# Softmax denominators of an attention layer: f32 matmuls, or bf16 matmuls of three exact parts, five visits later

## The chip, the cores and the metric

The kernel runs on the 8 cores of one Trainium2 chip, without communication between them. Each core computes 1024 of the 8192 output rows: cores 0 to 3 the first batch, cores 4 to 7 the second. The metric is the device time of the slowest core in microseconds. Only VectorE, ScalarE, TensorE, GpSimd and the DMA queues of SyncE and GpSimd are used. In the views they are called DVE, ACT, PE (PEld for its weight loads), POOL and SP.

## The reference, cut to what matters

```python
x = x + attn(layernorm(x))      # x is (2, 4096, 2048) f32
x = x + ffn(layernorm(x))
# attn: q, k, v = x @ W + b; 32 heads of width 64
scores  = einsum('bdsh,bdth->bdst', q, k) / sqrt(32)
weights = softmax(scores, axis=-1)          # = exp(s - bound) / denominator
feats   = einsum('bdst,bdth->bdsh', weights, v)
attn    = feats @ Wo + bo
# ffn: silu(x @ Wg) * (x @ Wu) @ Wd, weights (int - 128) * scale, hidden 5632
```

The denominator of a query is the sum of the exponentials of its scores over the 4096 keys.

## The kernel before, in words

**Stages.** First all 4096 rows of the batch are normalised and turned into `lnxT`. Then 16 head pairs `p` are worked off. Last come the output projection, the second layernorm and the feed-forward layer. The change is in the second of these stages.

**Passes and visits.** For one head pair `p` and one half `h` of the core's 1024 queries (512 of them) the kernel makes a pass `ps = 2p + h`, 32 passes in all. A pass has 12 visits `j = 0` to `11`, 384 visits `V` in all. A visit takes two or three blocks of 128 keys: `NB = [3, 3, 2, 2, 3, 3, 3, 2, 2, 3, 3, 3]`. Visits 2, 3, 7 and 8 have two blocks; below they are called light.

**TensorE in a visit** (the loop over VISITS in `tensor`, from L636 on): wait for the exponentials of the visit before (`s_xb`); scores of this visit, for head A into banks 0 to 2 (L646) and for head B into banks 3 to 5 (L648); exponentials times values of the visit before, both heads in bank 6, A in partitions 0 to 63 (L601), B in partitions 64 to 127 (L603); in some visits extra work; then a piece of the projection of the next head pair's q, k or v in bank 7 (L546), 16 matmuls in most visits and 8 in visits 2, 3, 7, 8, 10 and 11. Matmuls at L646 and L648 use different rows of the array, those at L601 and L603 different columns, and the trace shows them two by two at the same time. The extra work is: the denominators in visit 2 (L611, L612), and a norm unit (L555, four matmuls with the squares of the next keys or queries, bank 5) in visits 2 and 7 of a pass with h = 0 and in visit 2 of a pass with h = 1 (`UNIT_AT`).

**ScalarE in a visit**: copy a finished projection out of bank 7 (L832), then the exponentials of head A and of head B (L871), which write `ptA` and `ptB`, two buffers each. The exponentials of visit V wait until VectorE has added those of visit V - 2 (`v_sm`). In visit 0 it also copies bank 6 to `avs` (L855). In visit 2 it takes the reciprocal of the denominators of the pass before, as Ln (L846) and Exp (L848), into `rden`.

**VectorE in a visit**: adds `ptA` and `ptB` to `acc`, which has three slots of 512 columns for each head, in f32 (L1103), or in visit 0 copies them there (L1100). In visit 0, ahead of that, it sums the three slots of the pass before into `tot`, 1024 columns of f32 (L1050, L1052). In visit 4, ahead of its adds, `feature` multiplies `avs` by `rden` into `ft` (L1066). Two visits with h = 0 and one with h = 1 start with a maximum of a norm unit (L1006), which TensorE awaits (`v_n`) in visits 4 and 9.

**Where a denominator goes.** `tot` holds for each of 128 partitions a partial sum. The sum over partitions is a matmul with a matrix of ones: `ones64` (f32) with `tot` (f32), 64 equal rows for each head, into bank 2. Bank 2 is the third score bank of head A, so it is free in light visits only: TensorE waits in visit 4 for the Ln (`s_ln`) before it writes scores there again.

**GpSimd** squares new keys and queries (L320), as soon as they are copied. **SyncE** issues in the order of its program: transposing DMAs of new values (L446), the round trip of the norm bound through DRAM (L454, L456), and in visit 6 the store of `ft` (L480).

The lines touched by the change: 97 to 103 (helpers), 142 to 188 (buffers), `pool` at L296, `sync` at L476, `denominators` at L607, the waits at L638 and L655 of the visit loop of `tensor`, the call of `reciprocals` at L875, and `feature`'s call at L1090.

```python
if j == 4 and V > 12:
    t.wait_ge(s_ln, V // 12)
if j in (4, 9) and UNITS[V]:
    t.wait_ge(v_n, UNITS[V])
```

Of the kernel before, what the change touches and what calls it, by code (L numbers as in the profile page):

```python
# [8 lines left out]
BF16 = mybir.dt.bfloat16  # L9
# [7 lines left out]
NP = 16  # L17
# [79 lines left out]
assert _o == 16  # L97


def scored(p, block):  # L100

    j = max(i for i in range(12) if B0[i] <= block)
    return (2 * p + 1) * 12 + j + 1


def build():
# [26 lines left out]
    def alloc(name, shape, dtype, at=None):  # L133
        a = off[0] if at is None else at
        t = nc.alloc_sbuf_tensor_at(name, shape, dtype, offset=a)
        if at is None:
            per = mybir.dt.size(dtype)
            for s in shape[1:]:
                per *= s
            off[0] = a + ((per + 31) // 32) * 32  # L140
        return t

    identb = alloc("identb", [128, 128], BF16)
    ones64 = alloc("ones64", [128, 64], F32)
    ones32 = alloc("ones32", [128, 32], BF16)
    bqr = alloc("bqr", [128, 16], F32)
    bqs = alloc("bqs", [128, 16], F32)
    bks = alloc("bks", [128, 16], F32)
# [35 lines left out]
    vt.append(alloc("vt2", [128, 512], BF16, at=T + 32768))  # L184
    ft = [alloc("ft0", [128, 512], BF16, at=T + 34816), alloc("ft1", [128, 512], BF16, at=T + 35840)]
    nbc = alloc("nbc", [128, 256], F32, at=T + 36864)
    assert T + 37888 <= 229344

    xst = [alloc("xst%d" % i, [128, D], F32, at=T + 8192 * i) for i in range(4)]
# [45 lines left out]
    def sem(name):  # L235
# [14 lines left out]
    t_sa, t_sb, s_xa, s_xb, t_av = sem("t_sa"), sem("t_sb"), sem("s_xa"), sem("s_xb"), sem("t_av")  # L250
    v_sm, v_tot, t_dn, s_avs, s_ln, s_rd = (sem("v_sm"), sem("v_tot"), sem("t_dn"), sem("s_avs"),
                                            sem("s_ln"), sem("s_rd"))
    v_ft, d_ft = sem("v_ft"), [sem("d_ft0"), sem("d_ft1")]

    d_wc, d_res, d_fl, d_wo, d_bo, g_bo = (sem("d_wc"), [sem("d_res%d" % i) for i in range(8)],
# [38 lines left out]
        return (v_pr, r + 1) if r < NA else (s_pr, r + 1 - NA)  # L294

    def pool(g):  # L296
        for tile, val in ((identb[:, :], 0.0), (ones64[:, :], 1.0), (ones32[:, :], 0.0), (epst[:, :], EPS),
                          (n128[:, :], -128.0), (nmax[:, :], 0.0)):
            g.memset(tile, val).then_inc(g_set, 1)
        g.wait_ge(g_set, 6)  # L300
        g.affine_select(out=identb[:, :], in_=identb[:, :], compare_op=ALU.not_equal, fill=1.0, base=0,
                        pattern=[[-1, 128]], channel_multiplier=1).then_inc(g_set, 1)
        g.wait_ge(g_set, 7)
        g.memset(ones32[0:64, 0:16], 1.0).then_inc(g_set, 1)
        g.wait_ge(g_set, 8)
        g.memset(ones32[64:128, 16:32], 1.0).then_inc(g_set, 1)
        g.dma_start(out=wkb[:, :], in_=wk[0][:, :]).then_inc(d_wk, 16)
        g.dma_start(out=wvb[:, :], in_=wv[0][:, :]).then_inc(d_wv, 16)
# [121 lines left out]
    def sync(e):  # L430
# [38 lines left out]
        for V, (p, h, j) in enumerate(VISITS):  # L469
            r = ends(V - 1)  # L470
            if r is not None and RING[r][0] == "v":
                values(RING[r])
            if h == 1 and j == 4 and p < NP - 1:
                bound(p + 1)
            ps = V // 12
            if j == 6 and ps:  # L476
                q = ps - 1
                e.wait_ge(v_ft, ps)
                if q // 2 < NP - 1:
                    e.dma_start(out=featsD[q // 2][:, (q % 2) * 512:(q % 2 + 1) * 512],  # L480
                                in_=ft[q % 2][:, :]).then_inc(d_ft[q % 2], 16)
            if p == NP - 2 and h == 1 and j == 5:

                e.wait_ge(t_pr, MADE[-1])
                e.wait_ge(d_wc, 16 * 16)
                e.dma_start(out=wob[0][:, :], in_=woD[0].rearrange("r c x -> r (c x)")).then_inc(d_wo[0], 16)
            if p == NP - 2 and h == 1 and j == 7:
                e.wait_ge(d_ft[0], 16 * 15)
                for q in range(NP - 1):
                    e.dma_start(out=featsT[:, q * TO:q * TO + 512], in_=featsD[q][:, 0:512]).then_inc(d_fl[0], 16)  # L490
                for i in range(4):
                    e.dma_start(out=res[:, i * D:(i + 1) * D], in_=xb[i * 128:(i + 1) * 128, :]).then_inc(d_res[i], 16)
            if p == NP - 1 and h == 0:
                if j == 0:
                    e.wait_ge(d_ft[1], 16 * 14)
                    for q in range(NP - 2):
                        e.dma_start(out=featsT[:, q * TO + 512:(q + 1) * TO],
                                    in_=featsD[q][:, 512:1024]).then_inc(d_fl[1], 16)
                if j == 7:
                    e.wait_ge(d_ft[1], 16 * 15)  # L500
                    q = NP - 2
                    e.dma_start(out=featsT[:, q * TO + 512:(q + 1) * TO], in_=featsD[q][:, 512:1024]).then_inc(d_fl[2], 16)
                    for i in range(4, 8):
                        e.dma_start(out=res[:, i * D:(i + 1) * D], in_=xb[i * 128:(i + 1) * 128, :]).then_inc(d_res[i], 16)

                    e.dma_start(out=wol[:, :], in_=woD[0][:, 7, 1024:2048]).then_inc(d_wo[1], 16)

                    for c in (0, 8):
                        e.dma_start(out=wob[1][:, c * TO:(c + 4) * TO], in_=woD[1][:, c // 2:c // 2 + 2, :].rearrange(
                            "r c x -> r (c x)")).then_inc(d_wo[1], 16)  # L510
# [29 lines left out]
    def tensor(t):  # L540
# [15 lines left out]
                             sq[:, i * 512:(i + 1) * 512], start=True, stop=True)  # L556
            k.then_inc(done, 1)

        t.wait_ge(g_set, 9)
        r = 0  # L560
        squares = {2: 2, 0: 6, 1: 10}
        for n in range(33):
# [42 lines left out]
            k.then_inc(t_av, 1)  # L605

        def denominators(ps):  # L607
            t.wait_ge(v_tot, 2 * ps + 2)
            if ps:
                t.wait_ge(s_ln, ps)  # L610
            t.matmul(PSA[0:64, 1024:1536], ones64[:, :], tot[:, 0:512], start=True, stop=True)  # L611
            t.matmul(PSA[64:128, 1024:1536], ones64[:, :], tot[:, 512:1024], start=True, stop=True).then_inc(t_dn, 1)  # L612

# [20 lines left out]
        for V, (p, h, j) in enumerate(VISITS):  # L634

            if V:  # L636
                t.wait_ge(s_xb, V)
            if j == 4 and V > 12:  # L638
                t.wait_ge(s_ln, V // 12)
            if j in (4, 9) and UNITS[V]:  # L640
                t.wait_ge(v_n, UNITS[V])
            if h == 0 and j == 0 and p:
                t.wait_ge(*copied(("q", p, 1)))
            for s in range(NB[j]):
                b = B0[j] + s
                ka = t.matmul(bkf(s), kc[p % 2][0:64, b * 128:(b + 1) * 128],  # L646
                              qc[p % 2][0:64, h * 512:(h + 1) * 512], start=True, stop=True)
                kb = t.matmul(bkf(3 + s), kc[p % 2][64:128, b * 128:(b + 1) * 128],  # L648
                              qc[p % 2][64:128, h * 512:(h + 1) * 512], start=True, stop=True)
                if s == NB[j] - 1:  # L650
                    ka.then_inc(t_sa, 1)
                    kb.then_inc(t_sb, 1)
            if V:
                weighted(V - 1)
            if j == 2 and V > 12:  # L655
                denominators(V // 12 - 1)
            u = unit_in(V)
            if u is not None:
                t.wait_ge(g_sq, 10 * (p + 1) + {0: 4, 1: 8, 2: 10}[u])
                unit(p + 1, u, 5, t_n)  # L660
            if PIECES[V]:
                r, m0, m1 = PIECES[V]
                if m0 == 0:
                    t.wait_ge(*copied(RING[r - 1]))
                    t.wait_ge(*loaded(RING[r][0], RING[r][1]))
                group(r, m0, m1, 7)
            if V in OUTS:
                out_part(*OUTS[V])
# [113 lines left out]
                    k.then_inc(t_dw, 1)  # L782

    def scalar(s):
        s.wait_ge(g_set, 9)

        def scale_and_shift(n, stats, done):

# [69 lines left out]
        for V, (p, h, j) in enumerate(VISITS):  # L858
            if h == 0 and j == 0:
                s.wait_ge(v_bd, p + 1)  # L860
            r = ends(V - 1)
            if r is not None:
                out_of(r)
            if V >= 2:

                s.wait_ge(t_av, V - 1)
                s.wait_ge(v_sm, 2 * (V - 1))
            w = NB[j] * 512
            for half, (t_s, s_x, pt, bank) in enumerate(((t_sa, s_xa, ptA, 0), (t_sb, s_xb, ptB, 3))):
                s.wait_ge(t_s, V + 1)  # L870
                s.activation(out=pt[V % 2][:, 0:w], in_=PSA[:, bank * 512:bank * 512 + w], func=AF.Exp,  # L871
                             bias=biasP[p % 2][:, half:half + 1], scale=1.0).then_inc(s_x, 1)
            if j == 0 and V:
                features(V // 12 - 1)
            if j == 2 and V > 12:  # L875
                reciprocals(V // 12 - 1)
            if h == 1 and j == 8 and p < NP - 1:
                bound(p + 1)
# [86 lines left out]
    def vector(v):  # L965
# [79 lines left out]
        def total(ps):  # L1045
# [5 lines left out]
            v.wait_ge(v_tot, 2 * ps + 1)  # L1051
            v.tensor_tensor(out=tot2, in0=tot2, in1=acc3[:, :, 2, :], op=ALU.add).then_inc(v_tot, 1)  # L1052

        def feature(ps):

            p, h = ps // 2, ps % 2
# [19 lines left out]
        for V, (p, h, j) in enumerate(VISITS):  # L1076
# [10 lines left out]
                product(p + 1)  # L1087
            if h == 1 and j == 9 and p < NP - 1:
                negative(p + 1)
            if j == 4 and V > 12:  # L1090
                feature(V // 12 - 1)
            w = NB[j] * 512
            for half, (s_x, pt) in enumerate(((s_xa, ptA), (s_xb, ptB))):
# [183 lines left out]
```

## Time and profile before

| What | us |
|---|---|
| Median of 2 runs | 3073.67 (2853.71 and 3293.63) |
| The profiled execution, its own time | 2840.71 |
| Its span, slowest core (core 2) | 2839.2 |
| Spans of the other cores | 2830.1 to 2836.8 |

The span is the time from the first to the last instruction of the slowest core; 1.5 us of the execution's time lie around it. The 16 head pairs take from about 177 us to 1888 us of the span. The granted TensorE clock of all cores has a mean of 0.979 to 0.981 of full speed. A row of a view names an instruction's engine, line, what it writes and reads, and its shape; idle time of the engine just before it stands in brackets with what ended it.

### The profile page before, as it was taken

The numbers are of one execution on the slowest core, as the hardware profiler recorded it, in microseconds if no ns is written. First come the engines' busy times: TensorE is split into PE (matmuls) and PEld (weight loads), VectorE is DVE, ScalarE is ACT, GpSimd is POOL, SyncE is SP. The second block draws the span as 40 slices with busy tenths as digits, with TensorE's granted clock in tenths as the row PEclk, the third lists the DMA queues.
The fourth block names the chain that finished last, engine by engine and source line by source line (L and its number), as shares of the span: only waits on it lengthen the run. The fifth ranks groups of instructions, "written<-read, shape, count | busy, mean of one in ns | idle before, by whom it ended". The sixth has DMA issues, their size and how long they took to land.

```text
span 2839.2 us, 41566 instructions; the slowest of 8 cores (2830.1 to 2839.2 us)
## 1 busy us (share of the span) xinstructions
PE 2635.4 (93%) x13921; PEld 1066.7 (38%) x14016; DVE 1961.7 (69%) x1935; ACT 1789.5 (63%) x1810; POOL 456.4 (16%) x421
## 2 busy tenths in 40 slices
PE   4889999999999999999999996687999999999998
PEld 3433333333333333333333331224444444444443
DVE  5848878888787887888888786967677767741111
ACT  4647777777777777777777775446555566643420
POOL 3531111120120120111111111403000000001100
PEclk9999999999999999999999997889999999999999
DMA  8912212212212221221221217313544444468840
GB/s 247 276 23 40 38 25 40 38 27 38 47 24 31 47 35 25 44 35 27 43 34 25 44 21 188 110 53 115 97 86 85 85 89 89 90 148 155 151 111 30
DMA packets 128863, 210.15 MB, mean 74 GB/s; under 512 B 78480, under 2 KB 88208, under 8 KB 121616
## 3 DMA queue, kind: packets, MB, share of 16 engines
q0 software_dynamic: 28512, 104.87, 21.4%
q1 hardware_dynamic: 100144, 102.61, 14.3%
q8 instruction: 119, 1.95, 0.3%
q14 instruction: 88, 0.72, 0.1%
HBM read 272.70 MB, written 29.11 MB: 106 GB/s over the span
## 4 chain that ended last, share of the span: by engine, by line
PE 80%; issue 6%; ACT 5%; DVE 5%; DMA 3%; POOL 1%; SPq 1%; DVEq 0%; ACTq 0%; POOLq 0%
PE PSA L546 30%; PE PSA L723 18%; PE PSA L778 10%; PE PSA L646 9%; PE PSA L601 7%; ACT ptB L871 3%; DVE acc L1103 2%; PE PSA L698 2%; DMA xst<-xb 1%; PE PSA L628 1%; PE PSA L611 1%; ACT ptA L871 1%; DMA normD<-nmax 1%; PE PSA L570 1%; DMA featsD<-ft 1%
## 5 line engine op out<-in xcount | busy, mean ns | idle before, releaser
L1103 DVE TENSOR_TENSOR acc<-acc,ptA 128x1536 f32<-128x1536 f32 (+1 forms) x352 | 586.8, 1667 | 298.3 <-ACT ptA L871 296.1
L871 ACT ACTIVATE ptA<-PSA,biasP 128x1536 bf16<-128x1536 f32 (+1 forms) x384 | 536.8, 1398 | 205.0 <-PE PSA L646 195.8
L1103 DVE TENSOR_TENSOR acc<-acc,ptB 128x1536 f32<-128x1536 f32 (+1 forms) x352 | 599.8, 1704 | 0.1
L871 ACT ACTIVATE ptB<-PSA,biasP 128x1536 bf16<-128x1536 f32 (+1 forms) x384 | 534.7, 1393 | 0.0
L546 PE MATMUL PSA<-lnxT,wvb 128*128 128x512 bf16 x2048 | 472.0, 380 | 0.0
L546 PE MATMUL PSA<-lnxT,wkb 128*128 128x512 bf16 x1920 | 446.4, 384 | 2.2 <-ACT lnxT L804 2.2
L646 PE MATMUL PSA<-qc,kc 64*128 64x512 bf16 x1024 | 290.6, 384 | 78.8 <-ACT ptB L871 66.4
L778 PE MATMUL PSA<-wdb,gu 128*128 128x512 bf16 x1380 | 303.2, 379 | 3.6 <-DVE gu L1148 1.6
L601 PE MATMUL PSA<-ptA,vc 128*64 128x512 bf16 x1024 | 299.5, 395 | 1.8 <-ACT ptB L871 1.8
L603 PE MATMUL PSA<-ptB,vc 128*64 128x512 bf16 x1024 | 299.5, 395 | 0.0
L648 PE MATMUL PSA<-qc,kc 64*128 64x512 bf16 x1024 | 292.6, 387 | 0.0
L546 PEld LDWEIGHTS PSA<-lnxT,wvb 128*128 128x128 bf16 x2048 | 186.5, 98 | 263.6 <-issue 62.4
L546 PEld LDWEIGHTS PSA<-lnxT,wkb 128*128 128x128 bf16 x1920 | 177.6, 99 | 256.9 <-issue 68.8
L723 PE MATMUL PSA<-xS,wS 128*128 128x512 bf16 x1034 | 241.0, 380 | 1.2
L320 POOL TENSOR_TENSOR sq<-kc 128x512 bf16<-128x512 bf16 x128 | 169.8, 1341 | 308.0 <-ACT kc L832 253.8
L885 ACT ACTIVATE wr<-wr,n 128x1024 bf16<-128x1024 bf16 x176 | 199.0, 1144 | 13.8 <-DMA wr<-wu 13.8
L1218 DVE TENSOR_TENSOR tmp<-PSA,sdb 128x512 f32<-128x512 f32 x32 | 22.1, 692 | 262.2 <-PE PSA L778 259.3
L778 PEld LDWEIGHTS PSA<-wdb,gu 128*128 128x128 bf16 x1408 | 137.5, 98 | 169.1 <-issue 3.9
L1138 DVE TENSOR_TENSOR wS<-wr 128x1024 bf16<-128x1024 bf16 x220 | 136.2, 685 | 87.4 <-ACT wr L885 87.4
L646 PEld LDWEIGHTS PSA<-qc,kc 64*128 64x128 bf16 x1024 | 69.2, 94 | 280.4 <-issue 252.7
L963 ACT ACTIVATE wdb<-wdb,n 128x2048 bf16<-128x2048 bf16 x44 | 87.8, 2001 | 127.2 <-DMA wdb<-wd 127.2
L723 PE MATMUL PSA<-xS,wr 128*128 128x512 bf16 x689 | 159.5, 382 | 8.6 <-DVE xS L1115 7.7
(110 smaller groups left out, 2681.9 us busy)
## 6 DMA issues: line engine op xcount, KB each, us to landing
xst<-xb SPq DMA_DIRECT2D x32, 1024.0 KB, 7.4
wr<-wg POOLq DMA_DIRECT2D x44, 512.0 KB, 6.9
wr<-wu POOLq DMA_DIRECT2D x44, 512.0 KB, 6.7
wdb<-wd POOLq DMA_DIRECT2D x44, 512.0 KB, 6.4
wvb<-wv POOLq DMA_DIRECT2D x16, 512.0 KB, 6.2
wqb<-wq POOLq DMA_DIRECT2D x16, 512.0 KB, 7.4
woD<-wo POOLq DMA_DIRECT2D x16, 512.0 KB, 9.5
res<-xb SPq DMA_DIRECT2D x8, 1024.0 KB, 11.8
```

Source lines behind the costliest of these rows:

```text
L320: g.tensor_tensor(out=sq[:, i * 512:(i + 1) * 512], in0=src[:, c0:c0 + 512], in1=src[:, c0:c0 + 512], op=ALU.mult).then_inc(g_sq, 1)
L546: i = t.matmul(bkf(bank), w[:, m * 128:(m + 1) * 128], lnx[:, 4 * tg:4 * tg + 4, m * 128:(m + 1) * 128], start=(m == 0), stop=(m == 15))
L601: t.matmul(PSA[0:64, 3072:3584], vc[p % 2][:, b * 128:b * 128 + 64], ptA[V % 2][:, s * 512:(s + 1) * 512], start=(b == 0), stop=(b == 31))
L603: k = t.matmul(PSA[64:128, 3072:3584], vc[p % 2][:, b * 128 + 64:(b + 1) * 128], ptB[V % 2][:, s * 512:(s + 1) * 512], start=(b == 0), sto ...
L646: ka = t.matmul(bkf(s), kc[p % 2][0:64, b * 128:(b + 1) * 128], qc[p % 2][0:64, h * 512:(h + 1) * 512], start=True, stop=True)
L648: kb = t.matmul(bkf(3 + s), kc[p % 2][64:128, b * 128:(b + 1) * 128], qc[p % 2][64:128, h * 512:(h + 1) * 512], start=True, stop=True)
L723: k = t.matmul(bkf(bank), w[:, f * 128:(f + 1) * 128], x[:, f * 512:(f + 1) * 512], start=(start and f == 0), stop=(stop and f == 7), skip ...
L778: k = t.matmul(bkf(tt), gu[:, hc * TO + tt * 128:hc * TO + (tt + 1) * 128], wdb[fb % 2][:, i * D + h * 512:i * D + (h + 1) * 512], start=( ...
L871: s.activation(out=pt[V % 2][:, 0:w], in_=PSA[:, bank * 512:bank * 512 + w], func=AF.Exp, bias=biasP[p % 2][:, half:half + 1], scale=1.0). ...
L885: s.activation(out=wr[q % 3][:, 1024 * i:1024 * (i + 1)], in_=wr[q % 3][:, 1024 * i:1024 * (i + 1)], func=AF.Identity, bias=n128[:, :], sc ...
L1103: v.tensor_tensor(out=dst, in0=dst, in1=src, op=ALU.add).then_inc(v_sm, 1)
L1138: v.tensor_tensor(out=ws[:, 1024 * i:1024 * (i + 1)], in0=w[:, x], in1=w[:, y], op=op).then_inc(v_ws, 1)
```

## The change

In passes 0 to 26 (`parted`), VectorE takes `tot` apart into three bf16 tiles: `t_hi` is `tot` rounded to bf16, `t_mid` the rest rounded to bf16, and `t_lo` what is left then. Their sum is `tot`. TensorE sums them over partitions with three bf16 matmuls for each head, one after the other into the same half of bank 2. VectorE's four new instructions stand ahead of the adds in visits 1 (two), 4 and 5. Denominators and reciprocals move from visit 2 to 7, the wait for the Ln and `feature` from visit 4 to 9, and the store of `ft` from visit 6 to 11 (`place`). `t_hi` lies over `rden`, `t_mid` over the two tiles of `ft`, and `t_lo` over the first half of `tot`. So the first part waits for the `feature` before, and the second for the two latest stores of `ft`. Passes 27 to 31 stay as they were.

```diff
+def parted(ps):
+    return ps < 2 * NP - 5
+def place(ps):
+    return (7, 9, 11) if parted(ps) else (2, 4, 6)
...
+    onesb = alloc("onesb", [128, 64], BF16)
...
+    t_hi = alloc("t_hi", [128, 1024], BF16, at=T + 30720)
+    t_mid = alloc("t_mid", [128, 1024], BF16, at=T + 34816)
+    t_lo = alloc("t_lo", [128, 1024], BF16, at=T + 24576)
...
-            if j == 6 and ps:
+            if ps and j == place(ps - 1)[2]:
                 q = ps - 1
                 e.wait_ge(v_ft, ps)
...
         def denominators(ps):
-            t.wait_ge(v_tot, 2 * ps + 2)
             if ps:
                 t.wait_ge(s_ln, ps)
+            if parted(ps):
+                t.wait_ge(v_spl, 4 * ps + 4)
+                for i, part in enumerate((t_hi, t_mid, t_lo)):
+                    t.matmul(PSA[0:64, 1024:1536], onesb[:, :], part[:, 0:512], start=(i == 0), stop=(i == 2))
+                    k = t.matmul(PSA[64:128, 1024:1536], onesb[:, :], part[:, 512:1024], start=(i == 0), stop=(i == 2))
+                k.then_inc(t_dn, 1)
+                return
+            t.wait_ge(v_tot, 2 * ps + 2)
...
-            if j == 4 and V > 12:
+            if V > 12 and j == place(V // 12 - 1)[1]:
                 t.wait_ge(s_ln, V // 12)
...
-            if j == 2 and V > 12:
+            if V > 12 and j == place(V // 12 - 1)[0]:
                 denominators(V // 12 - 1)
...
-            if j == 2 and V > 12:
+            if V > 12 and j == place(V // 12 - 1)[0]:
                 reciprocals(V // 12 - 1)
...
+        def part(ps, j):
+            if j == 1:
+                if ps:
+                    v.wait_ge(v_ft, ps)
+                v.wait_ge(v_tot, 2 * ps + 2)
+                v.tensor_copy(out=t_hi[:, :], in_=tot[:, :]).then_inc(v_spl, 1)
+                v.wait_ge(v_spl, 4 * ps + 1)
+                v.tensor_tensor(out=tot[:, :], in0=tot[:, :], in1=t_hi[:, :], op=ALU.subtract).then_inc(v_spl, 1)
+            elif j == 4:
+                if ps:
+                    v.wait_ge(d_ft[0], 16 * ((ps + 1) // 2))
+                if ps >= 2:
+                    v.wait_ge(d_ft[1], 16 * (ps // 2))
+                v.wait_ge(v_spl, 4 * ps + 2)
+                v.tensor_copy(out=t_mid[:, :], in_=tot[:, :]).then_inc(v_spl, 1)
+            else:
+                v.wait_ge(v_spl, 4 * ps + 3)
+                v.tensor_tensor(out=t_lo[:, :], in0=tot[:, :], in1=t_mid[:, :], op=ALU.subtract).then_inc(v_spl, 1)
...
+            if V > 12 and parted(V // 12 - 1) and j in (1, 4, 5):
+                part(V // 12 - 1, j)
-            if j == 4 and V > 12:
+            if V > 12 and j == place(V // 12 - 1)[1]:
                 feature(V // 12 - 1)
```

Besides, GpSimd fills one more constant tile at the start (`onesb`, 64 columns of bf16), and all counts of `g_set` rise by one.

## Rows read from the trace of the kernel before

**Rows 1.** The page: busy time and count of each engine; the chain that ended last

```profile
PE 2635.4 (93%) x13921; PEld 1066.7 (38%) x14016; DVE 1961.7 (69%) x1935; ACT 1789.5 (63%) x1810; POOL 456.4 (16%) x421
...
PE 80%; issue 6%; ACT 5%; DVE 5%; DMA 3%; POOL 1%; SPq 1%; DVEq 0%; ACTq 0%; POOLq 0%
```

**Rows 2.** Busy us (count) of PE, PEld, DVE, ACT, POOL; clock; DMA share, GB/s

```profile
1121.30:1173.70 52.40, 50.69 (x284) 18.51 (x285) 43.48 (x31) 39.60 (x37) 11.06 (x9) 1.00 0.25 44
...
391.20:1643.20 1252.00, 1212.68 (x6744) 442.73 (x6744) 1008.34 (x745) 955.75 (x889) 193.00 (x168) 1.00 0.22 35
```

**Rows 3.** Instruction groups of TensorE, 391.2 to 1643.2 us (24 passes)

```profile
L646 PE MATMUL PSA<-qc,kc 64*128 64x512 bf16 x768 | 213.6, 378 | 39.3 <-ACT ptB L871 30.2 <-issue 4.6 <-DVE nmax L1006 3.5
...
L611 PE MATMUL PSA<-tot,ones 128*64 128x512 f32 x48 | 24.5, 592 | 0.0
```

**Rows 4.** Timeline, visit 2 of pass 18 (h = 0): TensorE, then ScalarE's reciprocals

```profile
1132.48 0.38 PE L601 MATMUL PSA<-ptA,vc 128*64 128x512 bf16 x1
...
1132.70 0.59 PE L611 MATMUL PSA<-tot,ones 128*64 128x512 f32 x1
...
1133.13 0.59 PE L611 MATMUL PSA<-tot,ones 128*64 128x512 f32 x1
...
1133.65 0.40 PE L555 MATMUL PSA<-sq,ones 128*32 128x512 bf16 x4
...
1134.29 0.61 ACT L846 ACTIVATE rden<-PSA 128x512 f32<-128x512 f32 x1
...
1134.99 0.63 ACT L848 ACTIVATE rden<-rden 128x512 f32<-128x512 f32 x1
```

**Rows 5.** Timeline, visits 7 and 8 of the same pass, to the start of visit 9

```profile
1155.03 0.38 PE L601 MATMUL PSA<-ptA,vc 128*64 128x512 bf16 x1
...
1155.34 0.40 PE L555 MATMUL PSA<-sq,ones 128*32 128x512 bf16 x4
...
1159.21 1.11 ACT L871 ACTIVATE ptB<-PSA,biasP 128x1024 bf16<-128x1024 f32 x1
...
1160.81 0.37 PE L646 MATMUL PSA<-qc,kc 64*128 64x512 bf16 x1 [0.31 <-DVE nmax L1006]
```

**Rows 6.** Timeline, visits 7 and 8 of pass 17 (h = 1), to the start of visit 9

```profile
1102.09 0.39 PE L646 MATMUL PSA<-qc,kc 64*128 64x512 bf16 x1
...
1103.89 1.12 ACT L871 ACTIVATE ptB<-PSA,biasP 128x1024 bf16<-128x1024 f32 x1
...
1105.22 0.39 PE L646 MATMUL PSA<-qc,kc 64*128 64x512 bf16 x1
...
1105.92 1.11 ACT L871 ACTIVATE ptA<-PSA,biasP 128x1024 bf16<-128x1024 f32 x1 [0.92 <-PE PSA L646]
...
1106.94 1.11 ACT L871 ACTIVATE ptB<-PSA,biasP 128x1024 bf16<-128x1024 f32 x1
...
1108.30 0.37 PE L646 MATMUL PSA<-qc,kc 64*128 64x512 bf16 x1
```

**Rows 7.** Timeline, end of visit 3 of pass 18, and start of visit 4

```profile
1137.53 1.11 ACT L871 ACTIVATE ptB<-PSA,biasP 128x1024 bf16<-128x1024 f32 x1
...
1139.00 0.37 PE L646 MATMUL PSA<-qc,kc 64*128 64x512 bf16 x1 [0.19 <-issue]
```

**Rows 8.** Timeline of VectorE, pass 18, visits 0 to 2, with one of GpSimd's squares

```profile
1124.67 1.23 DVE L1052 TENSOR_TENSOR tot<-tot,acc 128x1024 f32<-128x1024 f32 x1
...
1126.88 0.95 DVE L1100 CAST acc<-ptB 128x1536 f32<-128x1536 bf16 x1
1129.04 1.76 DVE L1103 TENSOR_TENSOR acc<-acc,ptA 128x1536 f32<-128x1536 f32 x1 [1.21 <-ACT ptA L871]
...
1134.29 1.41 POOL L320 TENSOR_TENSOR sq<-kc 128x512 bf16<-128x512 bf16 x1 [1.58 <-PE PSA L555]
...
1134.72 2.06 DVE L1103 TENSOR_TENSOR acc<-acc,ptB 128x1024 f32<-128x1024 f32 x1
```

**Rows 9.** Stores of `ft`, all 30: from issue to landing

```profile
DMA to landing us min/median/max: 1.9/3.8/15.0
```

More of the change, by code:

```diff
@@ L252, in build @@
                                             sem("s_ln"), sem("s_rd"))
+    v_spl = sem("v_spl")
     v_ft, d_ft = sem("v_ft"), [sem("d_ft0"), sem("d_ft1")]
@@ L296, in pool @@
     def pool(g):
-        for tile, val in ((identb[:, :], 0.0), (ones64[:, :], 1.0), (ones32[:, :], 0.0), (epst[:, :], EPS),
+        for tile, val in ((identb[:, :], 0.0), (ones64[:, :], 1.0), (ones32[:, :], 0.0), (onesb[:, :], 1.0), (epst[:, :], EPS),
                           (n128[:, :], -128.0), (nmax[:, :], 0.0)):
             g.memset(tile, val).then_inc(g_set, 1)
-        g.wait_ge(g_set, 6)
+        g.wait_ge(g_set, 7)
         g.affine_select(out=identb[:, :], in_=identb[:, :], compare_op=ALU.not_equal, fill=1.0, base=0,
                         pattern=[[-1, 128]], channel_multiplier=1).then_inc(g_set, 1)
-        g.wait_ge(g_set, 7)
+        g.wait_ge(g_set, 8)
         g.memset(ones32[0:64, 0:16], 1.0).then_inc(g_set, 1)
-        g.wait_ge(g_set, 8)
+        g.wait_ge(g_set, 9)
         g.memset(ones32[64:128, 16:32], 1.0).then_inc(g_set, 1)
@@ L557, in unit @@
             k.then_inc(done, 1)
-        t.wait_ge(g_set, 9)
+        t.wait_ge(g_set, 10)
         r = 0
@@ L784, in scalar @@
     def scalar(s):
-        s.wait_ge(g_set, 9)
+        s.wait_ge(g_set, 10)
         def scale_and_shift(n, stats, done):
```

## The prediction

> **What bounds the kernel now.** The first view is the page. TensorE is busy 93% of the span, and the chain that ended last is TensorE for 80% [rows 1]. The reader is to see that time comes off mainly where TensorE's own work gets shorter. A mean over stages does not say this of one visit, so the second view is busy time by stretch: in the 24 steady passes TensorE is busy 1212.7 of 1252 us at full clock, VectorE 1008.3 (81%), ScalarE 955.8 (76%) [rows 2]. The third view, instruction groups of that stretch, tells what the other 39 us are: 39.3 us of idle time before the first scores of a visit, 30.2 of them until the second exponential of the visit before [rows 3]. So the loop is bound by TensorE in most visits, and in a few by the round scores, exponentials, scores. The last view, the timeline, is read visit by visit, since the change shortens one visit and lengthens another.
>
> **The f32 sums removed from visit 2.** From the last product with values to the norm unit are 1133.65 - 1132.48 = 1.17 us with the denominators between [rows 4], and 1155.34 - 1155.03 = 0.31 us without them [rows 5]. The two f32 matmuls, which run beside each other, cost 0.86 us of TensorE. The trace shows each as two records, 0.43 us apart. Without them visit 2 has the work of visit 7 with h = 1, 3.13 us, and a norm unit on top, while the round of exponentials sets the end of a light visit at 3.08 us (1105.22 to 1108.30 [rows 6]). So TensorE keeps the end and all 0.86 us count.
>
> **The bf16 sums added to visit 7.** Three pairs, each a matmul for head A and one for head B on the same columns of the array as the products with values. From the last of those to whatever follows on the same columns it is 0.22 us [rows 4], and 0.86 / 4 = 0.215 us is a pass of 512 columns. So 3 x 0.215 = 0.65 us. The lower end is this too, as 512 columns can't be streamed faster in any row here. The upper end is the 0.43 us between the two records of an f32 pair [rows 4], if the weight loads of these small matrices don't hide: 1.29 us. I take 0.65, since the products with values load two 64-column matrices for each pair as well and hide them.
>
> **Visit 7 with h = 1** has no norm unit and lasts 1105.22 - 1102.09 = 3.13 us, and its second exponential ends at 1105.01, 0.21 us before the next scores [rows 6]. It is bound by TensorE, if narrowly, so 0.65 us are added in full.
>
> **The wait for the Ln moves from visit 4 to 9.** It is not late in either, but it is one more wait in front of the scores of a visit that ScalarE's round has held up. In visit 4 three waits stand there (`s_xb`, `s_ln`, `v_n`), and the scores start 1139.00 - 1138.64 = 0.36 us behind the end of the exponential [rows 7]. In visit 9 there are two, and it is 1108.30 - 1108.05 = 0.25 us [rows 6]. One wait is 0.11 us: visit 3 becomes 0.11 shorter and visit 8 with h = 1 0.11 longer. With h = 0 visit 9 starts 0.49 us behind the exponential (1159.21 + 1.11 to 1160.81), because it waits for VectorE's maximum, idle 0.31 us [rows 5]. Visit 7 will be 0.65 us longer, which makes the maximum early, and 0.36 us remain: 0.13 us less. Ends for these small terms are nothing and double.
>
> **ScalarE's reciprocals in visit 7.** Ln and Exp take 1134.99 + 0.63 - 1134.29 = 1.33 us [rows 4]. Put behind the exponentials of visit 7 with h = 1, they end at about 1105.01 + 1.33 - 0.12 = 1106.2 (the 0.12 is the overlap that rows 4's Ln has with the exponential before it). The next exponential starts at 1105.92 before and 0.65 us later after, 1106.57. They fit, with 0.35 us to spare. Their input is ready: in visit 2 the f32 records end at 1133.72, 0.57 us before Ln starts [rows 4], and three bf16 pairs start at the same place of a visit and are 0.21 us shorter. With h = 0 visit 7 is longer and the margin wider. So nothing. Without that cover it costs up to 1.33 us a pass.
>
> **VectorE's four instructions.** Two subtractions of 1024 f32 columns, 1.23 us each by `tot`'s own sum [rows 8]. Two casts of 1024 columns: the cast of 1536 takes 0.95 us [rows 8], 0.64 us for 1024; the upper end is 1.23, as a sum of f32. I take 0.65, because the cast is the same kind of operation. That is 3.8 us a pass, 4.9 at the upper end, with some 0.1 us for each wait of VectorE for itself. In the pass with the most VectorE work 52.40 - 43.48 = 8.9 us are idle [rows 2]. Visit 1: the casts of visit 0 end at 1127.83 and the first add starts at 1129.04; the two new ones take 2.1 us (2.7 at most), so the add starts 0.9 to 1.5 us late. The exponentials that need its buffer are those of visit 3, at 1136.5 (1.0 before the second one [rows 7]), or 1135.7 with visit 2 shortened. The adds now end near 1132.5, after the change near 1134: margin 1.7 us at least. Visit 4: the second cast takes the place of `feature`. Visit 5: 1.3 us more, ahead of adds whose buffer is needed two visits later, as above. What was queued behind all these are adds and, in the pass with h = 0, the maxima, none of them late. So all four are worth nothing. The VectorE page of the Trainium skill ("VectorE: DVE Perf Modes", tier table) gives the cast of f32 in SBUF twice the rate of an f32 sum; an estimate from its figure for 2048 columns is 0.7 us, and if instead only single rate were had, the sum would stay the same, by the margins above.
>
> **Stores of `ft`.** The second part, in visit 4, waits for stores issued in visit 11 before. SyncE comes by there in program order, with no transposing DMA issued in that visit. From visit 11 to visit 4 are five visits, some 21 us by the mean of 1252.0 / 288 = 4.35 us a visit [rows 2], and the slowest of 30 stores landed after 15.0 us [rows 9]. Nothing, and if it failed, the adds of visit 4 have the margin of those above before anyone waits. `part` in visit 1 waits for a `feature` of a visit long past. The constant tile at the start lies beside the first loads: nothing.
>
> **The sum.** h = 0: -0.86 + 0.65 - 0.11 - 0.13 = -0.45 us; h = 1: -0.86 + 0.65 - 0.11 + 0.11 = -0.21 us. Denominators of passes 0 to 26 are taken in passes 1 to 27, 14 of h = 1 and 13 of h = 0: 13 x 0.45 + 14 x 0.21 = 8.8 us. The profiled execution's own time is 2840.7 us (span 2839.2 and 1.5 around it), so 2840.7 - 8.8 = 2831.9 us, 0.3% less. The median shown, 3073.7, is the mean of two runs far apart, 2853.7 and 3293.6. I forecast against the profiled time, and the lower of the two lies 13 us above it, which widens my range upwards.
>
> **Rivals.**
> - *Nothing comes of it.* The bf16 pairs cost more than they stream, say 0.86 us in all, and the small terms cancel: 2840.7. For it: six more weight loads and a sum of only 8.8 us. Against it: the spacing of 0.22 us [rows 4].
> - *The bf16 pairs cost 1.29 us.* Then 27 x 0.64 = 17.3 us go back: 2831.9 + 17.3 = 2849.2, slower than before. This decides from 0.33 us a pair. Against it: a product with values is followed on its columns after 0.22 us.
> - *ScalarE's pair doesn't fit in visit 7.* If Ln starts later than 0.35 us behind the exponentials, the rest pushes the exponentials of visit 8, a visit that their round bounds. In full, 27 x 1.33 = 35.9 us: 2867.8. Half of that is likelier, 2849.9. The times in rows 6 speak against it, but the margin is small.
> - *VectorE falls behind.* Beside a square of GpSimd an add of 1024 takes 2.06 us in place of 1.23 [rows 8]. If each new operation met a square and had to wait for one of 1.41 us in full, the pass with h = 0 would have 3.8 + 4 x 1.41 = 9.4 us more for 8.9 - 0.45 of idle time, 1.0 over; with one more add 0.83 longer in each of the two light visits that the shift moves beside a square, 2.6 over. 13 x 2.6 = 34 us: 2831.9 + 34 = 2865.9. The page "SBUF — State Buffer" of the Trainium skill (SBUF: two separate sides) has such a rule, an exclusive lock for a whole instruction between the two engines. Against it: in the timeline squares run in visits 2 to 4 and 7 with h = 0 and beside few of the new operations.
> - All of them stay within 2%.
>
> **How the numbers follow.** My forecast 0.60, nothing 0.17, dear pairs 0.08, ScalarE 0.07, VectorE 0.05, and 0.03 for what I don't see. The predicted time is the likeliest's, 2831.9. The range reaches from 2816 (all small terms doubled, and one run's scatter) to 2862: it holds the forecast with the scatter of the runs shown, nothing, dear pairs and half of ScalarE's case. 2% of the time is 57 us, about what a measurement of this kernel can tell from no change. No case reaches it alone: faster by over 2% 0.01, slower by over 2% 0.03, within 0.96.
>
> **What would show it.** Right: visit 2 from score to score 0.86 us shorter, visit 7 0.65 longer (3.8 with h = 1); three pairs 0.215 us apart; TensorE's idle time before scores down from 39 us in 24 passes by some 4; casts of 0.65 us; no exponential that waits for an add; two passes 0.66 us shorter than the 104.3 us (1252.0 / 12 [rows 2]) of now. Wrong: pairs 0.43 apart, the exponential of visit 8 right behind the Exp without idle time, TensorE idle in visit 2, or VectorE waiting for a landing.

## The result, and the profile after

The changed kernel takes 2833.9 us (median of 27 runs) and the kernel before 2841.9 (median of 26). The ratio is 0.9976, with a 95% interval from 0.9969 to 0.9983: 6.8 us less, 4.8 to 8.8. In some executions the cores of one die, or of both, show a lower granted clock and take longer: the two medians hold them too, the ratios and their intervals do not, and in the trace of experiment 1, where cores 0 to 3 were so, core 4 is read. The forecast was 8.8 us less and a time of 2831.9. So the time lies inside the range, and the gain is smaller than forecast: the 8.8 us stand at the upper end of the measured interval. The profiled execution took 2835.6 us, with a span of 2834.0.

The stretch of 24 steady passes, by the page's engines and granted clock as in [rows 2], and the group of the first scores of a visit in it (idle time and what ended it stand last), as in [rows 3]:

```profile
389.60:1637.50 1247.90, 1207.53 (x6794) 444.14 (x6796) 1089.35 (x841) 955.95 (x889) 209.95 (x168) 1.00 0.23 35
```

```profile
L669 PE MATMUL PSA<-qc,kc 64*128 64x512 bf16 x769 | 214.0, 378 | 41.1 <-ACT ptB L894 31.3 <-issue 5.0 <-DVE nmax L1029 3.9
```

The stretch is 4.1 us shorter (1252.0 before). TensorE is busy 5.2 us less, VectorE 81 us more (1089.4 for 1008.3), ScalarE the same. Idle time of TensorE rose from 39.3 (1252.0 - 1212.7) to 40.4 us (1247.9 - 1207.5). The group's 41.1 us hold 0.7 more: it counts the first scores at both ends of the window (x769 for x768 before), and the idle time ahead of the first of them lies outside. I had expected the idle time to fall by some 4: that is the first sign of a step that went wrong.

Visit 7 of pass 18, timeline of the changed kernel, with the sums over partitions (L629), as in [rows 5] (each row of L629 has one of L630 beside it, for head B):

```profile
1150.64 0.38 PE L617 MATMUL PSA<-ptA,vc 128*64 128x512 bf16 x1
...
1150.86 0.38 PE L629 MATMUL PSA<-t_hi,onesb 128*64 128x512 bf16 x1
...
1151.07 0.38 PE L629 MATMUL PSA<-t_mid,onesb 128*64 128x512 bf16 x1
...
1151.29 0.38 PE L629 MATMUL PSA<-t_lo,onesb 128*64 128x512 bf16 x1
...
1151.60 0.40 PE L571 MATMUL PSA<-sq,ones 128*32 128x512 bf16 x4
```

The three pairs stand 0.21 to 0.22 us apart. From the last product with values to the norm unit are 0.96 us, where an empty place has 0.31 [rows 5], so the sums cost 0.65 us; in f32 they cost 0.86 [rows 4].

Visits 2 and 3 of the same pass, to the start of visit 4:

```profile
1127.84 0.39 PE L669 MATMUL PSA<-qc,kc 64*128 64x512 bf16 x1
...
1129.77 6.97 POOL L336 TENSOR_TENSOR sq<-kc 128x512 bf16<-128x512 bf16 x4 [0.73 <-PE PSA L571]
1129.92 1.97 DVE L1149 TENSOR_TENSOR acc<-acc,ptA 128x1024 f32<-128x1024 f32 x1 [0.48 <-ACT ptA L894]
1131.30 0.39 PE L669 MATMUL PSA<-qc,kc 64*128 64x512 bf16 x1
...
1131.81 2.06 DVE L1149 TENSOR_TENSOR acc<-acc,ptB 128x1024 f32<-128x1024 f32 x1
...
1133.02 1.11 ACT L894 ACTIVATE ptB<-PSA,biasP 128x1024 bf16<-128x1024 f32 x1
1133.79 0.68 DVE L1029 TENSOR_REDUCE nmax<-PSA 128x1 f32<-128x512 f32 x1
...
1134.62 0.37 PE L669 MATMUL PSA<-qc,kc 64*128 64x512 bf16 x1 [0.32 <-DVE nmax L1029]
```

Visit 2 lasts 1131.30 - 1127.84 = 3.46 us, for 4.33 before, as forecast. Visit 3 lasts 3.32 us. It had 3.18 before and I had forecast 3.07. Scores of visit 4 now wait for VectorE's maximum of the norm unit. In visit 2 that unit stands behind the products with values. GpSimd starts its squares as soon as the unit has read the old ones (1129.77), which falls on both adds of visit 2: 1.97 and 2.06 us in place of 1.23. The maximum stands behind them in VectorE's program. In the kernel before, where visit 2 of this pass began at 1131.49, VectorE had:

```profile
1133.58 1.23 DVE L1103 TENSOR_TENSOR acc<-acc,ptA 128x1024 f32<-128x1024 f32 x1 [1.11 <-ACT ptA L871]
...
1136.71 0.68 DVE L1006 TENSOR_REDUCE nmax<-PSA 128x1 f32<-128x512 f32 x1
```

There the squares started at 1134.29 [rows 8], behind the start of the first add, which kept its 1.23 us. The maximum ended at 1137.39, 1.25 us before the second exponential of visit 3 did (1138.64 [rows 7]). Now it ends at 1134.47, 0.34 us after that exponential (1134.13). Counted from the first scores of visit 2, the exponential ends 0.86 us earlier than before, and the maximum 0.73 us later, because without the f32 sums the squares come ahead of the first add. The two make the change of 1.59 us.

Visits 7 and 8 of pass 19 (h = 1), as in [rows 6], where ScalarE takes the reciprocals now:

```profile
1203.40 1.11 ACT L894 ACTIVATE ptB<-PSA,biasP 128x1024 bf16<-128x1024 f32 x1
1204.40 0.61 ACT L869 ACTIVATE rden<-PSA 128x512 f32<-128x512 f32 x1
1205.10 0.63 ACT L871 ACTIVATE rden<-rden 128x512 f32<-128x512 f32 x1
1205.39 0.39 PE L669 MATMUL PSA<-qc,kc 64*128 64x512 bf16 x1
...
1206.09 1.11 ACT L894 ACTIVATE ptA<-PSA,biasP 128x1024 bf16<-128x1024 f32 x1 [0.36 <-PE PSA L669]
```

Exp ends at 1205.73 (1205.10 + 0.63) and ScalarE still sits idle for 0.36 us, until the scores of visit 8. The forecast margin was 0.35.

VectorE around visit 1 and visits 4 and 5 of pass 18, as in [rows 8]:

```profile
1124.09 0.69 DVE L1084 CAST t_hi<-tot 128x1024 bf16<-128x1024 f32 x1
1124.88 1.22 DVE L1086 TENSOR_TENSOR tot<-tot,t_hi 128x1024 f32<-128x1024 f32 x1
1126.02 1.75 DVE L1149 TENSOR_TENSOR acc<-acc,ptA 128x1536 f32<-128x1536 f32 x1
...
1137.75 0.68 DVE L1093 CAST t_mid<-tot 128x1024 bf16<-128x1024 f32 x1
...
1141.69 1.21 DVE L1096 TENSOR_TENSOR t_lo<-tot,t_mid 128x1024 bf16<-128x1024 f32 x1
```

### The profile page after: what moved, and what is told of

Its sections match the earlier page's. It is cut to its first block, busy times and chain, and to the rows that moved or that the text cites. A ratio compares the mean times of both kernels' runs of the same rounds, so it can differ in the third digit from the quotient of the medians.

```text
span 2834.0 us, 42063 instructions; the slowest of 8 cores (2827.9 to 2834.0 us)
## 1 busy us (share of the span) xinstructions
PE 2633.8 (93%) x14070; PEld 1068.4 (38%) x14070; DVE 2051.7 (72%) x2043; ACT 1789.3 (63%) x1810; POOL 476.4 (17%) x422
## 4 chain that ended last, share of the span: by engine, by line
PE 79%; issue 6%; ACT 5%; DMA 4%; DVE 4%; POOL 1%; SPq 1%; DVEq 0%; ACTq 0%; POOLq 0%
PE PSA L562 29%; PE PSA L746 19%; PE PSA L801 11%; PE PSA L669 8%; PE PSA L617 7%; ACT ptB L894 4%; DVE acc L1149 2%; PE PSA L721 2%; PE PSA L651 1%; DMA xst<-xb 1%; ACT ptA L894 1%; DMA normD<-nmax 1%; DMA nbc<-normD 1%; DMA featsD<-ft 1%; PE PSA L629 1%
## 5 line engine op out<-in xcount | busy, mean ns | idle before, releaser
L1149 DVE TENSOR_TENSOR acc<-acc,ptA 128x1536 f32<-128x1536 f32 (+1 forms) x352 | 580.3, 1649 | 180.9 <-ACT ptA L894 180.1
L336 POOL TENSOR_TENSOR sq<-kc 128x512 bf16<-128x512 bf16 x128 | 182.0, 1436 | 301.9 <-ACT kc L855 258.6
```

The source lines that it names most:

```text
L336: g.tensor_tensor(out=sq[:, i * 512:(i + 1) * 512], in0=src[:, c0:c0 + 512], in1=src[:, c0:c0 + 512], op=ALU.mult).then_inc(g_sq, 1)
L1149: v.tensor_tensor(out=dst, in0=dst, in1=src, op=ALU.add).then_inc(v_sm, 1)
```

## The experiments

Each is measured against the kernel before on the same chip. Visit numbers are as above. A window of 24 steady passes is cut from each trace at the same starts of passes, so that the rest of the execution doesn't blur it; these rows stand at the end of the section. In all ten traces the visits other than 2, 3, 7, 8 and 11 keep their length within 0.1 us in the mean of the stretch.

**1. The move without the parts.** Denominators in f32 in visit 7 (wait for Ln in 9, store in 11); VectorE makes no parts.

```diff
-            if parted(ps):
+            if False:
...
-            if V > 12 and parted(V // 12 - 1) and j in (1, 4, 5):
+            if False:
```

> f32 denominators as before, but in visit 7 (wait for Ln in 9, store in 11), and no bf16 parts. Theory A (the gain is the shorter sums alone, 27 x 0.215 us; what the move gives back in one light visit it takes in the other): ratio 1.000, at most 0.001 off. Rival B (the move itself is what gains, since a light visit with h = 1 has TensorE idle beside it): 0.998 or less. Second question, visit 3 with h = 0, which got longer in the changed kernel (3.31 us for 3.18): theory C (visit 2 lost the 0.86 us that covered VectorE's maximum) says 3.31 here too; rival D (VectorE's two new instructions in visit 1 make the maximum late) says 3.07 to 3.10 here.

Measured: 1.0003 (0.9982 to 1.0025). Timeline of core 4, start of visit 4 of pass 18:

```profile
1137.28 0.39 PE L669 MATMUL PSA<-qc,kc 64*128 64x512 bf16 x1
...
1139.77 0.68 DVE L1029 TENSOR_REDUCE nmax<-PSA 128x1 f32<-128x512 f32 x1
...
1140.59 0.37 PE L669 MATMUL PSA<-qc,kc 64*128 64x512 bf16 x1 [0.32 <-DVE nmax L1029]
```

Visit 3 lasts 3.31 us here too, without any new instruction of VectorE. So it is theory C: the move uncovered the wait, not VectorE's parts. Rival D falls. And the move alone is worth nothing, theory A: the interval only just leaves out rival B's 0.998, but the steady stretch, 1252.9 us for 1252.0, is no shorter at all.

**2. Two of three parts.** The lowest part is left out of the sum; VectorE still makes it.

```diff
-                for i, part in enumerate((t_hi, t_mid, t_lo)):
+                for i, part in enumerate((t_hi, t_mid)):
...
-                    ... start=(i == 0), stop=(i == 2))
+                    ... start=(i == 0), stop=(i == 1))
```

> As the changed kernel, but TensorE sums only the first two parts; the lowest part is left out of the denominators (VectorE still makes it). Theory A (each bf16 pair costs TensorE its 0.215 us in full, since visit 7 is bound by TensorE): 27 x 0.215 = 5.8 us less than the changed kernel, ratio 0.9955 to 0.996 against before; visit 7 with h = 1 3.58 us for 3.79. Rival B (some of it is hidden by the round of exponentials or by ScalarE's Ln and Exp, which now stand in visit 7): less than 2 us below the changed kernel, 0.997.

Measured: 0.9963 (0.9947 to 0.9979), 0.0003 above theory A's range; the interval does not tell 0.9976 from 0.996. The steady stretch does: 5.1 us shorter than that of the changed kernel, 0.21 us for each of 24 sums, and visit 7 with h = 1 takes 3.57 us for 3.79. A pair costs the 0.21 us by which the pairs follow one another, and nothing of visit 7 is hidden. Theory A.

**3. All parts in visit 1, denominators in visit 2.**

```diff
-    return (7, 9, 11) if parted(ps) else (2, 4, 6)
+    return (2, 4, 6)
...
-            if V > 12 and parted(V // 12 - 1) and j in (1, 4, 5):
-                part(V // 12 - 1, j)
+            if V > 12 and parted(V // 12 - 1) and j == 1:
+                for k in (1, 4, 5):
+                    part(V // 12 - 1, k)
```

> All four of VectorE's new instructions in visit 1, denominators in visit 2 as before. VectorE ends the four some 4.2 us after its casts of visit 0, so the adds of visit 1 start 3.0 us late, but the parts are ready when TensorE comes to them. Theory A (the five visits are needed, because the maximum of visit 2's norm unit comes behind the late adds): visit 3 with h = 0 0.5 to 1.2 us longer, the pass with h = 1 0.2 us shorter than before, ratio 0.9995 to 1.004. Rival B (VectorE's margins are so wide that the place doesn't matter): 0.9975 to 0.998, as the changed kernel. Rival C (VectorE falls behind altogether, exponentials wait for adds in both passes): over 1.005.

Measured: 1.0030 (1.0016 to 1.0043), slower by 0.3%, clear of the noise. VectorE and the start of visit 4 in pass 18:

```profile
1132.97 0.69 DVE L1084 CAST t_hi<-tot 128x1024 bf16<-128x1024 f32 x1
...
1137.03 1.75 DVE L1150 TENSOR_TENSOR acc<-acc,ptA 128x1536 f32<-128x1536 f32 x1
...
1140.37 2.06 DVE L1150 TENSOR_TENSOR acc<-acc,ptA 128x1024 f32<-128x1024 f32 x1
1142.35 2.06 DVE L1150 TENSOR_TENSOR acc<-acc,ptB 128x1024 f32<-128x1024 f32 x1
1144.33 0.68 DVE L1029 TENSOR_REDUCE nmax<-PSA 128x1 f32<-128x512 f32 x1
```

```profile
1145.15 0.37 PE L669 MATMUL PSA<-qc,kc 64*128 64x512 bf16 x1 [1.33 <-DVE nmax L1029]
```

The parts themselves are ready in time: the last one at 1137.12, and TensorE starts its sums at 1137.92. But the adds start 4.06 us behind the first cast, VectorE has no idle time left until the maximum, and TensorE waits 1.33 us for it in the pass with h = 0. There visit 3 takes 4.32 us for 3.18; in the pass with h = 1 it keeps its 3.18. So the five visits are there for VectorE's maximum. Theory A, in the upper half of its range. Rival C falls: in the whole stretch two exponentials wait for an add, 2.1 us in all.

**4. The maximum in its own visit.** VectorE takes it between the adds of head A and head B of the unit's visit.

```diff
-            u = unit_in(V - 1) if V else None
-            if u is not None:
-                maxima(p + 1, u, 5, 3 * (p + 1) + u + 1, v_n)
...
             for half, (s_x, pt) in enumerate(((s_xa, ptA), (s_xb, ptB))):
+                u = unit_in(V)
+                if half == 1 and u is not None:
+                    maxima(p + 1, u, 5, 3 * (p + 1) + u + 1, v_n)
...
```

The call of `key_maximum`, not shown, moves with it.

> As the changed kernel, but VectorE takes the maximum of a norm unit between the two adds of the unit's own visit, not ahead of the adds of the next. Theory C (TensorE waits in visit 3 with h = 0 for this maximum): the visit goes from 3.31 to 3.07 to 3.10 us, 15 passes, some 3 us less than the changed kernel, ratio 0.9965 to 0.997. Rival E (the wait is for something else that ends at the same time, or the maximum waits for TensorE in the middle of the adds and these get late instead): no less than the changed kernel, 0.9975 or more.

Measured: 0.9965 (0.9952 to 0.9978). The group of first scores in the steady stretch:

```profile
L669 PE MATMUL PSA<-qc,kc 64*128 64x512 bf16 x769 | 214.0, 378 | 38.0 <-ACT ptB L894 31.2 <-issue 4.9
```

The wait for the maximum (3.9 us) is gone from the list, visit 3 with h = 0 takes 3.07 us, and the stretch is 3.0 us shorter, 0.25 us for each of 12 passes with h = 0. Theory C. The ratios' intervals overlap, so this rests on the stretch.

**5. Waits that are met early stand first.** TensorE's waits for the Ln, the maximum and the queries ahead of the wait for the exponentials.

```diff
-            if V:
-                t.wait_ge(s_xb, V)
             if V > 12 and j == place(V // 12 - 1)[1]:
                 t.wait_ge(s_ln, V // 12)
...
             if h == 0 and j == 0 and p:
                 t.wait_ge(*copied(("q", p, 1)))
+            if V:
+                t.wait_ge(s_xb, V)
```

> As the changed kernel, but TensorE's waits for the Ln, the maximum and the queries stand ahead of its wait for the exponentials. Theory A (a wait that has long been met costs 0.11 us if it stands behind the wait that is met last, and nothing ahead of it): visit 3 with h = 1 goes from 3.08 to 2.99 us, visit 8 from 3.18 to 2.99 in both passes, visit 11 with h = 1 from 4.13 to 4.02; visit 3 with h = 0, where the maximum is met last, from 3.31 to 3.42. Sum -0.47 us for two passes, 15 times, -7 us against the changed kernel, ratio 0.995 to 0.9955 against before. Rival B (order doesn't matter, the 0.11 us is something else): 0.9976, no visit changed.

Measured: 0.9951 (0.9932 to 0.9970). Pass 19, visit 8, and pass 18, start of visit 4:

```profile
1200.31 0.39 PE L669 MATMUL PSA<-qc,kc 64*128 64x512 bf16 x1
...
1202.02 1.11 ACT L894 ACTIVATE ptB<-PSA,biasP 128x1024 bf16<-128x1024 f32 x1
...
1203.27 0.37 PE L669 MATMUL PSA<-qc,kc 64*128 64x512 bf16 x1
```

```profile
1129.86 0.37 PE L669 MATMUL PSA<-qc,kc 64*128 64x512 bf16 x1 [0.43 <-DVE nmax L1029]
```

Visit 8 is 2.96 us, and scores follow the exponential after 0.14 us, where it was 0.25 with two waits [rows 6] and 0.36 with three [rows 7]. With h = 0 it is 2.96 too. In visit 3 with h = 0 the maximum is met last, the wait for the exponentials now stands behind it, and the idle time grew by 0.11 to 0.43 us. Both signs came as expected, so it is the order. Theory A. For two passes the visits changed by 0.56 us, somewhat more than the 0.47 expected, since they come down to 2.96 us and not to 2.99.

**6. Both together.** The edits of 4 and 5 on the changed kernel.

> The changed kernel with both: waits reordered and the maximum between the two adds of its own visit. Theory (both terms add up, and visit 3 with h = 0 also comes to 2.99 us): -0.9 us for two passes against the changed kernel, -13.5 us, ratio 0.9925 to 0.9935 against before. Rival (TensorE gets the time back as waits for exponentials in visits 10 and 11, or VectorE falls behind): 0.9955 or more.

Measured: 0.9921 (0.9907 to 0.9935), the fastest of all, 0.0004 below the range expected. Its first scores:

```profile
L669 PE MATMUL PSA<-qc,kc 64*128 64x512 bf16 x768 | 213.6, 378 | 29.1 <-ACT ptB L894 29.1
```

What is left is idle time of 0.6 us behind the exponentials of each of the visits 10 and 11, which neither edit touches.

**7. The reordered waits on the kernel before.** The edit of 5, with `j == 4 and V > 12` as it was.

> The kernel before, with the reordered waits alone. Theory A: visit 3 from 3.18 to 2.99 us in both passes, visit 8 with h = 1 from 3.08 to 2.99, visit 11 with h = 1 0.11 shorter, visit 8 with h = 0, where the maximum is met last, from 3.31 to 3.42: -0.47 us for two passes, -7 us, ratio 0.997 to 0.998. Rival B (order doesn't matter): 1.000.

Measured: 0.9969 (0.9957 to 0.9982), 0.0001 below the range of theory A, and clear of rival B. Visit 3 takes 2.96 us in both passes, and visit 8 with h = 0 went from 3.31 to 3.41.

**8. Both on the kernel before.**

> The kernel before, with the waits reordered and the maximum in its own visit. It tells what the bf16 parts are worth when no wait of a light visit is left over. Theory A (27 x 0.215 us = 5.8 us, whatever stands around them): ratio 0.995 to 0.9955 here, 0.002 above the changed kernel with both. Rival B (the gain was due to what moved): as low as the changed kernel with both, 0.993.

Measured: 0.9947 (0.9934 to 0.9960), 0.0003 below the range of theory A. Number 6 is 0.0026 below it, but the ends of the two intervals overlap, so here too the stretch decides. The steady stretch of 24 passes, in the order 1 (core 4), 2, 3, 4, 5, 6, 7, 8, one fence for each trace:

```profile
392.60:1645.50 1252.90, 1212.56 (x6746) 442.84 (x6748) 998.12 (x745) 955.95 (x889) 205.03 (x168) 1.00 0.23 35
```

```profile
391.40:1634.20 1242.80, 1202.34 (x6746) 441.47 (x6748) 1090.55 (x841) 955.31 (x889) 211.23 (x168) 1.00 0.23 35
```

```profile
390.20:1652.00 1261.80, 1207.76 (x6792) 444.29 (x6792) 1091.34 (x841) 956.02 (x889) 215.11 (x168) 1.00 0.23 35
```

```profile
389.70:1634.60 1244.90, 1207.59 (x6794) 444.55 (x6796) 1089.46 (x841) 955.40 (x889) 199.93 (x168) 1.00 0.22 35
```

```profile
388.70:1629.70 1241.00, 1206.64 (x6792) 444.06 (x6792) 1089.05 (x841) 955.82 (x889) 210.69 (x168) 1.00 0.23 35
```

```profile
385.20:1620.50 1235.30, 1206.19 (x6792) 444.03 (x6792) 1090.16 (x841) 955.39 (x889) 198.46 (x168) 1.00 0.23 35
```

```profile
390.10:1635.60 1245.50, 1211.75 (x6744) 442.85 (x6744) 1003.45 (x745) 955.29 (x889) 197.02 (x168) 1.00 0.23 35
```

```profile
389.20:1629.60 1240.40, 1211.43 (x6746) 442.75 (x6747) 987.12 (x745) 955.32 (x889) 193.24 (x168) 1.00 0.24 35
```

The first number after the window is its length. The bf16 parts against f32 sums, with everything else alike, is to be read twice: the changed kernel against number 1, 1252.9 - 1247.9 = 5.0 us, and number 6 against number 8, 1240.4 - 1235.3 = 5.1 us. Both are 0.21 us for each of 24 sums. Two parts against three gave 5.1 as well. So it is theory A.

## Why the prediction came out as it did

- **What bounds.** Confirmed for visits 2 and 7: TensorE's own work counts in full there (experiments 1, 2 and 8). VectorE works 81 us more in the stretch, and no visit got longer by it (experiment 1, without that work, has the same visits 3 and 8 in the median).
- **f32 sums removed, 0.86 us; bf16 sums added, 0.65 us.** Both as forecast, in the timeline and by experiments 1 and 2. The rivals of dear pairs and of nothing gained fall with the spacing of 0.21 us.
- **The step that failed: visit 3 with h = 0.** The prediction put it at -0.11 us, as the wait for the Ln goes away. It was +0.13 us in each of the 12 passes (3.18 to 3.31), because another wait was late in its place, that for VectorE's maximum. I had seen this wait in visit 8 and let it vanish there, since visit 7 gets longer, which is what happened. I didn't carry the same argument over to visit 2, which gets shorter. The two exchange places: what covers the unit of one light visit uncovers the other. Nor did I see that the squares would come ahead of the first add of visit 2, which makes the maximum itself 0.73 us later; my rival on VectorE has such an add, 0.83 us longer in each of two light visits, but the sum puts it at nothing. The missed 0.24 us in 13 passes are 3.1 us: 8.8 - 3.1 = 5.7 us, inside the measured interval of 4.8 to 8.8. Experiment 1 shows that the move does it, 4 that the maximum is what is awaited. That squares come first is read from the traces; no run changed GpSimd's order.
- **One wait is 0.11 us.** Shown by 5, in both directions. With h = 1 visit 3 gave it (3.18 to 3.08) and visit 8 took it (3.08 to 3.18). With h = 0 visit 8 went from 3.31 to 3.18, the 0.13 forecast.
- **ScalarE's reciprocals fit** with 0.36 us left; that rival falls.
- **VectorE's four instructions cost nothing.** Right in the place chosen. The cast takes 0.69 us, where I took 0.65. The estimate from the Trainium skill ("VectorE: DVE Perf Modes", tier table) was 0.7 us, and the trace agrees. The claim that squares run beside few of the new operations was too weak: the last subtraction meets one in every pass with h = 1. Over all passes, and in pass 19:

```profile
L1096 DVE TENSOR_TENSOR t_lo<-tot,t_mid x27: 1210/2080/2086, 256.8 to 1608.2; 128x1024 bf16<-128x1024 f32 x27
```

```profile
1192.49 1.03 POOL L336 TENSOR_TENSOR sq<-kc 128x512 bf16<-128x512 bf16 x1 [4.94 <-ACT kc L855]
1192.53 2.08 DVE L1096 TENSOR_TENSOR t_lo<-tot,t_mid 128x1024 bf16<-128x1024 f32 x1
```

  (Shortest, median and longest in ns.) It takes 2.08 us there and 1.21 with h = 0. It cost nothing, as these passes have idle time there, and no exponential of the stretch waits for an add: the rival on VectorE falls. Experiment 3 shows how near the edge is: with 2.1 us more in visit 1, and the sums in visit 2, the maximum is 1.33 us late. I took the margin from the exponentials, which need the adds two visits later, and not from the maximum, which stands behind the adds in VectorE's program and is needed in the next visit.
- **Stores of `ft`.** The slowest landed after 17.7 us, for 15.0 before; the distance of some 21 us still holds, and VectorE waited for no landing of `ft`:

```profile
DMA to landing us min/median/max: 1.7/1.8/17.7
```

- **Two passes 0.66 us shorter.** The windows give 104.33 - 1247.9 / 12 = 0.34 us. The terms as measured give 0.42 (h = 0: -0.86 + 0.65 + 0.13 - 0.13; h = 1: -0.86 + 0.65 - 0.10 + 0.10). Most of the rest sits in single visits with h = 1: four of the twelve visits 8 last 3.22 to 3.35 us where the others have 3.18, and one visit 3 lasts 3.35 where the others have 3.08. Why these do is open.
- **Idle time down by some 4 us.** My own small terms add up to less: 0.11 + 0.13 for h = 0 and nothing for h = 1 are 0.24 us for two passes, 2.9 us in 24. It rose by 1.1. The missed 0.24 us of visit 3 are 2.9 of the 4.0 us between the two.
- **What luck there was.** Counted from the median before, the terms as measured give 2841.9 - 5.7 = 2836.2 us. That the median came out at 2833.9, 2.0 us from a forecast that missed 3.1, is owed to scatter, in a measurement whose interval is 4 us wide.

## What to carry to other kernels

When work moves from one visit of a loop to another, ask of both visits what it covered, and put every wait there through the same sum. An engine's margin is the least over all who wait for it, not that of the one you first thought of. Put waits that have long been met ahead of the one that is met last: each that stands behind it costs 0.11 us here. With the maximum taken earlier as well, the kernel before came to 0.9947, about twice the gain of the change (0.9976), and the changed kernel to 0.9921.

## What the runs showed of the hardware

- In these traces a wait of TensorE that has long been met costs 0.11 us behind the wait met last, and nothing ahead of it: scores follow the exponential after 0.14, 0.25 and 0.36 us with none, one and two such waits behind.
- VectorE's adds and subtractions with two operands in SBUF and GpSimd's squares take turns. The one that starts second takes longer, by a little less than the first still had to run: the square at 1192.49 above takes its 1.03 us as without company (1.04), and the subtraction that starts 0.04 us behind it ends 1.08 us after it, 2.08 us for 1.21. Visit 2 of the kernel before has both orders: the first add (1133.58) starts ahead of the square of 1134.29 [rows 8] and keeps its 1.23 us, and the square takes 1.41 us; the second add starts while the square runs, ends 1.08 us after it, and takes 2.06. The Trainium skill's page "SBUF — State Buffer" (SBUF: two separate sides) speaks of an exclusive lock that the instruction that starts first holds to its end, and the traces agree. VectorE's maximum, which reads PSUM, keeps its 0.68 us while GpSimd squares (1133.79 in visit 3 above).
- Two matmuls on different halves of the array's columns run beside each other in f32 as in bf16. The f32 pair costs 0.86 us, four times the 0.21 us by which bf16 pairs follow one another, so three bf16 parts save one such step, for both heads at once.
